# A scratch tensor between two stages is stored in another order of its rows

## The chip, the cores and the metric

The kernel runs on one core of one Trainium2 chip. The metric is the device time of one execution in microseconds (us), lower is better; it is given as the median of several runs. Engines are named as the profile names them: PE is TensorE (PEld its weight load), DVE VectorE, ACT ScalarE, POOL GpSimd, and SP the sync engine, which in this kernel issues all transfers.

## The reference, cut to what matters

The input is `x` of shape (8, 32, 128, 128) in float32. Four blocks are applied in a row, each to a normalized copy of `x` and added back. The change lies in the third of them, a "snake" convolution with nine taps whose sampling rows are shifted by learned offsets:

```
off = conv3x3(x, w_off) + b_off                 # 18 channels
off = tanh(group_norm(off, groups=9))
y_off = off[:, :9]                              # only these nine are used
up   = cumsum(y_off[:, 5:], axis=1)
down = cumsum(y_off[:, :4][:, ::-1], axis=1)[:, ::-1]
y = row + concat([down, 0, up]); x = column + tap - 4
out = relu(group_norm(einsum(bilinear_sample(x, y, x), w_dsc) + b_dsc))
```

The step offsets of the change's name are `tanh(...)` of these nine channels, for every image, row and column: 9 x 128 x 128 values of each image.

## The kernel before

The eight images are worked on in two groups of four (`g` = 0 and 1); with 32 channels each, a group fills the 128 partitions. For each group the stages run one after the other, and each stage is a block of its own that all engines enter together and leave together: `residual`, `snake_offsets`, `snake`, `residual` again, `dcn_offsets`, and the last block's `dcn_dense`. A stage's work starts only when every engine has ended the stage before, and `snake_offsets` ends only when SP has seen all its stores land.

**`snake_offsets`** computes the offsets into the tile `raw` (128 partitions, 4 images, 16 rows, 128 columns). PE runs the convolution, ACT empties the banks into `raw`, DVE gathers statistics, and after a short chain for the norm ACT applies tanh in place, one instruction for each image (L1188). In `raw`, partition 32q + 16·odd + ch holds channel ch, and in it row number k of an image is the image's row 8k + 2q + odd. So one partition holds every eighth row of four images, and its 16 rows of one image lie in a row, 8 KB of them.

SP stores `raw` to the scratch tensor `steps` in DRAM, 16 transfers for a group (L1165). The first eight are issued when tanh of images 0 and 1 is done, the other eight when that of images 2 and 3 is. Each takes nine partitions and two images, 144 KB. `steps` was laid out as channel, image, row, column, so that each row of 128 columns, 512 bytes, goes to an address of its own, eight rows on from the one before.

**`snake`** reads `steps` back in another arrangement. The picture is worked on in eight windows of 16 rows. For each window SP fills one of two tiles `rw` with four transfers of 64 KB (L1297): two ranges of four channels, and for each the upper and lower eight rows of the window, into 16 partitions each, which are 4 channels by 4 images. With the old layout each of the 16 partitions gets one run of 4 KB. Windows 0 and 1 are loaded at the start, window `win` + 2 when PE has spread the last block of window `win`. Behind those loads stand, in SP's own order, the stores of the stage's output (`pre`, L1309).

The start of `snake` is serial: POOL draws row numbers into `rw` (L1318), DVE turns them into positions and pads `xn` (L1499 to L1508), then SP issues the loads, and PE's first matmul (`broadcast`, L1369) waits for the four loads of window 0.

Of the kernel before, what the change touches and what calls it, by code (L numbers as in the profile page):

```python
# [7 lines left out]
F32 = mybir.dt.float32  # L8
# [6 lines left out]
B, C, H, W = 8, 32, 128, 128  # L15
P = 128
GI = P // C
NG = B // GI
# [1080 lines left out]
def restore(nc, k, xn, x3, g):  # L1099


    x3_v = x3.rearrange("(g b) c h w -> g (b c) h w", g=NG)[g]
    NU = 8
    UR = H // NU
    with ExitStack() as ctx:
        s = Space(nc, ctx, f"restore{g}")
        xg = s.sb("x", [P, H, W])
        ready = s.sem("ready")
        stored = s.sem("stored")
        block = ctx.enter_context(nc.Block())  # L1110

        @block.scalar
        def _(act):
            for u in range(NU):
                act.activation(xg[:, u * UR:(u + 1) * UR, :], xn[:, PAD + u * UR:PAD + (u + 1) * UR, PAD:PAD + W], ACT.Identity,
                               bias=k.mean[:, :], scale=k.std[:, :]).then_inc(ready, 1)

        @block.sync
        def _(sp):
            for u in range(NU):  # L1120
                sp.wait_ge(ready, u + 1)
                sp.dma_start(x3_v[:, u * UR:(u + 1) * UR, :], xg[:, u * UR:(u + 1) * UR, :]).then_inc(stored, 16)
            sp.wait_ge(stored, 16 * NU)


def snake_offsets(nc, k, xn, steps, g):
# [5 lines left out]
    with ExitStack() as ctx:  # L1132
        s = Space(nc, ctx, f"snakeoff{g}")
        conv = TileConv(s, xn, k.w_off2, 7, NU, 12, lambda u, q: 8 * UI * u + 2 * q, 8)
        raw = s.sb("raw", [P, GI, KR, W])
# [18 lines left out]
        stored = s.sem("stored")  # L1154
        block = ctx.enter_context(nc.Block())

        @block.sync
        def _(sp):
            for half in range(2):
                sp.wait_ge(tanh_ready, 2 * half + 2)  # L1160
                of = slice(2 * half, 2 * half + 2)
                for q in range(4):
                    for odd in range(2):
                        p0 = C * q + HC * odd
                        sp.dma_start(steps[:, of, 2 * q + odd::8, :], raw[p0:p0 + Y_CH, of, :, :]).then_inc(stored, 16)  # L1165
            sp.wait_ge(stored, 16 * 16)

        @block.tensor
# [52 lines left out]
SR, SW = 16, 32  # L1221
# [5 lines left out]
Y_CH = 9  # L1227
# [3 lines left out]
def snake(nc, k, xn, steps, pre, g):  # L1231
# [10 lines left out]
    with ExitStack() as ctx:  # L1242
        s = Space(nc, ctx, f"snake{g}")
        rw = [s.sb(f"rw{i}", [P, SR // 2, W]) for i in range(2)]
# [31 lines left out]
        stored = [s.sem(f"stored{i}") for i in range(2)]  # L1276
# [13 lines left out]
        @block.sync  # L1290
        def _(sp):
            def load(win):
                for tau, ch in ((0, 5), (1, 0)):
                    for rho in range(2):
                        r = 64 * tau + 32 * rho
                        h0 = win * SR + 8 * rho
                        sp.dma_start(rw[win % 2][r:r + 16, :, :], steps[ch:ch + 4, :, h0:h0 + 8, :].rearrange("c b h w -> (c b) h w")  # L1297
                                     ).then_inc(loaded[win % 2], 16)

            sp.wait_ge(padded, 2)  # L1300
            load(0)
            load(1)
            for win in range(NWIN):
                if win + 2 < NWIN:
                    sp.wait_ge(spread, 2 * NB * (win + 1))
                    load(win + 2)
                for i in range(NO):
                    sp.wait_ge(out_copied, win * NB + 2 * (i + 1))
                    sp.dma_start(pre[:, win * SR:(win + 1) * SR, i * OW:(i + 1) * OW], ob[i][:, :, :]).then_inc(stored[i], 16)  # L1309
            for i in range(NO):  # L1310
                sp.wait_ge(stored[i], 16 * NWIN)
# [1090 lines left out]
def build(nc, a, out):  # L2402
    x1 = nc.dram_tensor("x1", (B, C, H, W), F32).ap()
    x3 = nc.dram_tensor("x3", (B, C, H, W), F32).ap()
    pre = [nc.dram_tensor(f"pre{g}", (P, H, W), F32).ap() for g in range(NG)]
    offs = [nc.dram_tensor(f"offs{g}", (OFF_CH, GI, H, W), F32).ap() for g in range(NG)]
    by_row = nc.dram_tensor("by_row", (H, W, OFFS), F32).ap()
    steps = [nc.dram_tensor(f"steps{g}", (Y_CH, GI, H, W), F32).ap() for g in range(NG)]
    table = nc.dram_tensor("table", (GI * PX, C), F32).ap()
    with ExitStack() as ctx:  # L2410
        k = Kept(nc, ctx)
        with ExitStack() as gate_ctx:
            k.for_gate(nc, gate_ctx)
            make_weights(nc, a, k)
            make_tables(nc, k)
            blur(nc, a["x"], a["L0_conv_sigma"], x1)
            gate_conv(nc, k, x1)
            gate_scale(nc, k)
        xn = ctx.enter_context(nc.sbuf_tensor("xn", [P, HP, HP], F32))
        for g in range(NG):  # L2420
            x1_g = x1.rearrange("(g b) c h w -> g (b c) h w", g=NG)[g]
            residual(nc, k, x1_g, True, ACT.Silu, k.gate[:, g, 0:1], k.gate[:, g, 1:2], xn, g)
            snake_offsets(nc, k, xn, steps[g], g)
            snake(nc, k, xn, steps[g], pre[g], g)
            residual(nc, k, pre[g], False, ACT.Relu, k.snake_gn[:, 0:1], k.snake_gn[:, 1:2], xn, g)
            dcn_offsets(nc, k, xn, offs[g], g)
            dense = nc.values_load(k.dense[:, :], min_val=0, max_val=1)
            with nc.If(dense > 0):
                dcn_dense(nc, k, xn, offs[g], out, g)
            with nc.Else():  # L2430
                restore(nc, k, xn, x3, g)
                offsets_by_row(nc, k, offs[g], by_row, g)
                dcn_gather(nc, k, xn, by_row, table, x3, out, g)
# [40 lines left out]
```

## Time and profile before

| | us |
|---|---|
| median of 3 runs (3055.12 to 3060.22) | 3055.51 |
| the profiled execution: time | 3057.67 |
| the profiled execution: span | 3055.6 |
| group 0: first store of `steps` issued, to POOL's first work in `snake` | 615.65 to 644.89 |
| group 0: first load of `rw` issued, to PE's first matmul in `snake` | 652.16 to 656.20 |
| group 1: the same stretch of stores | 1896.28 to 1925.65 |
| group 1: the same stretch of loads | 1932.95 to 1936.97 |

Over the whole span PE is busy for 80%, DVE for 58%, ACT for 50% and POOL for 34%. These are means over stages that have different limits. The stage that the change touches is read by itself: between the last matmul of `snake_offsets` and the first of `snake`, PE does nothing. In the windows view, the "DMA share" is the mean busy share of the 16 DMA engines, so that share times 16 is a number of busy engines, and GB/s is what they moved.

### The profile page before, as it was taken

To read this page: it belongs to the slowest core of one execution; us is meant where nothing else is said; L and a number is where in the kernel's file an instruction comes from. 1 tells how busy PE (TensorE), PEld (TensorE's weight loads), DVE (VectorE), ACT (ScalarE), POOL (GpSimd) and SP (SyncE) were. 2 spreads that over 40 slices of the span, in tenths; PEclk is the share of its full clock that TensorE was granted. 3 is DMA by queue.
4 is the path that set the end of the run, shared out by engine and by line. 5 is a ranking of instruction groups with operands and counts; after the bars stand their busy time and mean duration, and the time that the engine had idled before them with its cause. 6 is when DMAs were issued, how large, how long until landed. Compare 5 with 4: busy or idle time off the path is not lost. (4 is left out here: it accounts for less than half of the span.)

```text
span 3055.6 us, 98677 instructions
## 1 busy us (share of the span) xinstructions
PE 2441.4 (80%) x44813; PEld 1586.9 (52%) x44813; DVE 1772.6 (58%) x2823; ACT 1530.8 (50%) x1757; POOL 1028.2 (34%) x740
## 2 busy tenths in 40 slices
PE   1774992839999748699999927599995669999998
PEld 0673441527777524355555515477773334555555
DVE  5894656235555464467677661455555535666765
ACT  1222544225555544466666642355555435766665
POOL 0331000035555200555555300455551015555552
PEclk7897996869999969699999958799997787999999
DMA  1577712011111212122221130111113121111221
GB/s 40 161 204 135 107 28 110 3 39 30 28 29 32 73 70 61 48 67 66 69 66 64 52 119 16 36 27 30 27 27 132 25 56 53 66 67 66 68 68 40
DMA packets 221258, 191.40 MB, mean 63 GB/s; under 512 B 77036, under 2 KB 171808, under 8 KB 220832
## 3 DMA queue, kind: packets, MB, share of 16 engines
q1 hardware_dynamic: 220832, 185.02, 22.2%
q8 instruction: 353, 5.78, 0.8%
q14 instruction: 73, 0.60, 0.1%
HBM read 119.96 MB, written 65.01 MB: 61 GB/s over the span
## 5 line engine op out<-in xcount | busy, mean ns | idle before, releaser
L2180 PE MATMUL dense_spread<-dense_cp,kept_spread_yx 32*128 32x512 f32 x2432 | 478.3, 665 | 76.0 <-DVE dense_cp L2339 62.8
L1461 ACT ACTIVATE snake_samp<-snake_s 128x1024 f32<-128x1024 f32 x320 | 321.1, 1023 | 300.7 <-PE snake_s L1391 300.6
L2359 DVE TENSOR_TENSOR dense_hat<-dense_spread,dense_hat 128x1024 f32<-128x1024 f32 x256 | 301.6, 1220 | 236.2 <-PE dense_spread L2180 236.2
L1524 DVE TENSOR_SCALAR snake_hat<-snake_spread 128x1024 f32<-128x1024 f32 x256 | 301.6, 1220 | 206.4 <-PE snake_spread L1369 206.4
L2284 ACT ACTIVATE dense_hat<-dense_spread 128x1024 f32<-128x1024 f32 x256 | 248.5, 1021 | 322.8 <-PE dense_spread L2180 318.5
L1391 PE MATMUL snake_s<-snake_hat,snake_xt 64*64 64x128 f32 x10240 | 338.7, 275 | 19.1 <-ACT snake_samp L1461 18.9
L2230 PEld LDWEIGHTS dense_s<-dense_hat,dense_xt 64*64 64x64 f32 x11264 | 267.9, 134 | 145.5 <-ACT dense_samp L2304 94.6
L2304 ACT ACTIVATE dense_samp<-dense_s 128x864 f32<-128x864 f32 (+1 forms) x384 | 299.3, 834 | 67.0 <-PE dense_s L2230 66.9
L1391 PEld LDWEIGHTS snake_s<-snake_hat,snake_xt 64*64 64x64 f32 x10240 | 286.6, 134 | 85.2 <-issue 42.1
L2230 PE MATMUL dense_s<-dense_hat,dense_xt 64*64 64x108 f32 x11264 | 308.8, 257 | 0.5
L2242 PE MATMUL dense_s<-dense_samp,kept_w_dcn 64*64 64x264 f32 x4608 | 284.9, 388 | 3.6 <-ACT dense_samp L2304 3.6
L2180 PEld LDWEIGHTS dense_spread<-dense_cp,kept_spread_yx 32*128 32x128 f32 x2432 | 161.7, 189 | 213.0 <-DVE dense_cp L2339 69.4
L670 PE MATMUL dcnoff_acc<-xn,kept_w_off 32*32 32x512 f32 x4608 | 177.9, 625 | 111.9 <-PEq L46 111.9
L1406 PE MATMUL snake_s<-snake_samp,kept_w_dsc 64*64 64x256 f32 x4096 | 247.5, 379 | 0.2
L2242 PEld LDWEIGHTS dense_s<-dense_samp,kept_w_dcn 64*64 64x64 f32 x4608 | 164.1, 133 | 160.5 <-ACT dense_samp L2304 52.3
L1369 PE MATMUL snake_spread<-snake_rw,kept_spread_y 32*128 32x256 f32 x2048 | 152.3, 413 | 102.8 <-DMA snake_rw<-steps 92.7
L1329 POOL TENSOR_TENSOR snake_step<-xn 128x1240 f32<-128x1240 f32 (+1 forms) x64 | 176.6, 2760 | 102.5 <-DVE snake_xt L1516 93.0
L670 PE MATMUL snakeoff_acc<-xn,kept_w_off 32*32 32x512 f32 x3072 | 119.8, 637 | 113.2 <-PEq L46 113.2
L1337 POOL TENSOR_TENSOR snake_xt<-snake_xt,kept_of_pair 128x1280 f32<-128x1280 f32 x64 | 148.5, 2321 | 162.6 <-ACT snake_xt L1455 162.6
L670 PEld LDWEIGHTS dcnoff_acc<-xn,kept_w_off 32*32 32x32 f32 x4608 | 109.2, 106 | 177.9 <-issue 148.1
L2339 DVE TENSOR_SCALAR dense_cp<-dense_cp,kept_clip 128x512 f32<-128x512 f32 (+1 forms) x192 | 173.6, 933 | 25.1 <-DMA dense_cp<-offs 25.1
L1406 PEld LDWEIGHTS snake_s<-snake_samp,kept_w_dsc 64*64 64x64 f32 x4096 | 147.5, 133 | 70.5 <-issue 21.2
(325 smaller groups left out, 3573.0 us busy)
## 6 DMA issues: line engine op xcount, KB each, us to landing
dense_cp<-offs SPq DMA_DIRECT2D x576, 56.0 KB
x<-blur_x SPq DMA_DIRECT2D x16, 1024.0 KB, 5.0
pre<-snake_ob SPq DMA_DIRECT2D x32, 512.0 KB, 4.2
out<-dense_xr SPq DMA_DIRECT2D x64, 256.0 KB, 3.1
gateconv_low<-x SPq DMA_DIRECT2D x24, 512.0 KB, 9.5
dense_cp<-offs SPq DMA_DIRECT2D x256, 48.0 KB
offs<-dcnoff_cm SPq DMA_DIRECT2D x64, 144.0 KB
residual0Silu_x<-x SPq DMA_DIRECT2D x16, 512.0 KB, 8.9
```

Source lines behind the costliest of these rows:

```text
L670: ins = pe.matmul(self.bank(n)[C * q:C * q + C, :], self.w[r, t, :], self.xn[r, r0:r0 + 3 * self.row_step + 1:self.row_step, PAD + dx - 1: ...
L1329: pool.tensor_tensor(step[:, :, 0:n].rearrange("p x q -> p q x"), xn[:, r0 + 1:r0 + 1 + n, c0:c0 + SU], xn[:, r0:r0 + n, c0:c0 + SU], ALU. ...
L1391: ins = pe.matmul(banks[64 * j:64 * j + 64, bp, m * P:(m + 1) * P], xt[u % 2][r, v, :, :].rearrange("p b c -> p (b c)"), strided(hat[u % 2 ...
L1406: ins = pe.matmul(banks[64 * bp:64 * bp + 64, to, 0:256], k.w_dsc[r, t, :], samp[u % 2][r, bp, m0:m0 + SW // 2, slot, :], start=False, sto ...
L1461: act.activation(samp[u % 2][:, :, i * MS:(i + 1) * MS, :, :].rearrange("p b m t h -> p b (m t h)"), sample_at(u, i)[:, :, :], ACT.Copy).t ...
L1524: ins = dve.tensor_scalar(strided(hat[u % 2][:, 0:1], GUARD + (4 * tau + 2 * half) * SW * SR, [[8, 2], [SW * SR, 2], [SR, SW], [1, 8]]), s ...
L2180: return pe.matmul(bank[:, :], k.spread_yx[r, kind, :], cp[u % 2][r, tile, :], start=True, stop=True)
L2230: ins = pe.matmul(strided(banks[64 * v:64 * v + 64, bp, 0:1], at * PW, [[2 * width, K2], [width, 2], [1, PW]]), xt[u % 2][r, 2 * n + v, :, ...
L2242: ins = pe.matmul(banks[64 * bp:64 * bp + 64, v, 0:2 * PC], k.w_dcn[r, t, r], samp[r, bp, SLOT[t], :, :].rearrange("p r x -> p (r x)"), st ...
L2284: act.activation(hat[u % 2][:, t:t + 2, :, 0:W].rearrange("p t r x -> p (t r) x"), p_hat[pair][:, :, :].rearrange("p t (r x) -> p (t r) x" ...
L2304: act.activation(samp[:, :, :, :, n0 * PW:(n0 + nn) * PW].rearrange("p b t r x -> p b (t r) x"), sample_at(u, i)[:, :, 0:nn * PN].rearrang ...
L2359: dve.tensor_tensor(h, p_hat[pair][:, :, :].rearrange("p t (r x) -> p (t r) x", x=W), h, ALU.mult).then_inc(main_ready, 1)
```

## The change

`steps` gets a fifth dimension: it is channel, image, row modulo 8, row divided by 8, column. With that, the 16 rows of an image that one partition of `raw` holds lie next to each other in DRAM, and a store writes two runs of 8 KB for each of its nine partitions, where it wrote 32 of 512 bytes. The eight rows of a window that one partition of `rw` wants then lie 8 KB apart, so that a load reads eight pieces of 512 bytes for each of its 16 partitions, where it read one run of 4 KB. The number of transfers, their bytes, their tiles, partitions, waits and order stay as they were; no other instruction moves on any engine.

```diff
@@ snake_offsets, SP
-                        sp.dma_start(steps[:, of, 2 * q + odd::8, :], raw[p0:p0 + Y_CH, of, :, :]).then_inc(stored, 16)
+                        sp.dma_start(steps[:, of, 2 * q + odd, :, :], raw[p0:p0 + Y_CH, of, :, :]).then_inc(stored, 16)
@@ snake, SP
-                        h0 = win * SR + 8 * rho
-                        sp.dma_start(rw[win % 2][r:r + 16, :, :], steps[ch:ch + 4, :, h0:h0 + 8, :].rearrange("c b h w -> (c b) h w")
+                        sp.dma_start(rw[win % 2][r:r + 16, :, :], steps[ch:ch + 4, :, :, 2 * win + rho, :].rearrange("c b h w -> (c b) h w")
@@ build
-    steps = [nc.dram_tensor(f"steps{g}", (Y_CH, GI, H, W), F32).ap() for g in range(NG)]
+    steps = [nc.dram_tensor(f"steps{g}", (Y_CH, GI, 8, H // 8, W), F32).ap() for g in range(NG)]
```

## Rows read from the trace of the kernel before

**Rows 1.** Timeline, group 0: start, us, engine, line, operation, count, idle before and releaser.

```profile
611.55 8.05 ACT L1188 ACTIVATE snakeoff_raw<-snakeoff_raw,snakeoff_coef 128x2048 f32<-128x2048 f32 x4
615.65 24.53 SPq L1165 DMA_DIRECT2D steps<-snakeoff_raw  x16
644.89 0.20 POOL L1316 MEMSET snake_hat<- 128x128 f32 x1 [151.23 <-POOLq L46]
...
656.20 2.09 PE L1369 MATMUL snake_spread<-snake_rw,kept_spread_y 32*128 32x256 f32 x16 [46.27 <-DMA snake_rw<-steps]
```

**Rows 2.** Timeline, group 1, the same stretch.

```profile
1896.28 24.50 SPq L1165 DMA_DIRECT2D steps<-snakeoff_raw  x16
1925.65 0.20 POOL L1316 MEMSET snake_hat<- 128x128 f32 x1 [149.24 <-POOLq L46]
1932.95 3.56 SPq L1297 DMA_DIRECT2D snake_rw<-steps  x8
...
1936.97 2.09 PE L1369 MATMUL snake_spread<-snake_rw,kept_spread_y 32*128 32x256 f32 x16 [46.41 <-DMA snake_rw<-steps]
```

**Rows 3.** Waits of SP's queue: line, for whom, us in total, times, longest.

```profile
SPq L1309 <- ACT snake_ob L1471: 519.0, 32, 23.7
SPq L1297 <- PE snake_spread L1369: 240.0, 12, 38.4
SPq L1132 <- DMA steps<-snakeoff_raw: 7.8, 2, 4.0
```

**Rows 4.** Windows: stretch, length, busy by engine, PEclk, DMA share, GB/s; stores of steps.

```profile
616.50:617.50 1.00, 0.00 (x0) 0.00 (x0) 0.00 (x0) 1.00 (x1) 0.00 (x0) 0.50 0.45 65
617.50:618.50 1.00, 0.00 (x0) 0.00 (x0) 0.00 (x0) 1.00 (x2) 0.00 (x0) 0.50 0.43 56
620.00:640.00 20.00, 0.00 (x0) 0.00 (x0) 0.00 (x0) 0.00 (x0) 0.00 (x0) 0.50 0.47 94
1898.50:1900.00 1.50, 0.00 (x0) 0.00 (x0) 0.00 (x0) 1.50 (x1) 0.00 (x0) 0.50 0.40 49
1900.00:1920.00 20.00, 0.00 (x0) 0.00 (x0) 0.00 (x0) 0.23 (x1) 0.00 (x0) 0.50 0.47 93
```

**Rows 5.** Windows: store of x1, load of residual, load of blur, load of gateconv.

```profile
103.00:106.00 3.00, 2.76 (x25) 2.57 (x24) 2.86 (x26) 1.20 (x2) 0.00 (x0) 1.00 1.02 290
500.00:508.00 8.00, 0.00 (x0) 0.00 (x0) 7.90 (x11) 5.50 (x5) 0.00 (x0) 0.50 1.03 414
76.00:80.00 4.00, 0.00 (x0) 0.00 (x0) 3.69 (x15) 0.00 (x0) 0.00 (x0) 0.50 1.06 291
265.00:269.00 4.00, 0.00 (x0) 0.00 (x0) 0.00 (x0) 0.00 (x0) 0.00 (x0) 0.50 1.26 178
```

**Rows 6.** Line L1165 in stretches of group 0: count, issue ns min/median/max, first and last start.

```profile
L1165 SPq DMA_DIRECT2D steps<-snakeoff_raw x2: 311/334/358, 615.7 to 616.0; - x2
L1165 SPq DMA_DIRECT2D steps<-snakeoff_raw x1: 2419/2419/2419, 616.4 to 616.4; - x1
L1165 SPq DMA_DIRECT2D steps<-snakeoff_raw x1: 2295/2295/2295, 618.9 to 618.9; - x1
L1165 SPq DMA_DIRECT2D steps<-snakeoff_raw x2: 1363/1496/1630, 621.2 to 622.6; - x2
```

**Rows 7.** Issues: line L1297's first four, its landing time, and other lines of SP.

```profile
L1297 SPq DMA_DIRECT2D snake_rw<-steps x4: 326/412/422, 652.2 to 653.5; - x4
DMA to landing us min/median/max: 2.0/2.4/3.3
L130 SPq DMA_DIRECT2D blur_x<-in_x x16: 684/692/3127, 67.4 to 221.3; - x16
```

**Rows 8.** Timeline of SP, group 0, the loads of windows 2 and 3 and the store behind.

```profile
694.37 1.69 SPq L1297 DMA_DIRECT2D snake_rw<-steps  x4
...
742.44 1.71 SPq L1297 DMA_DIRECT2D snake_rw<-steps  x4
749.75 0.38 SPq L1309 DMA_DIRECT2D pre<-snake_ob  x1
```

**Rows 9.** Page, section 2: packets of all transfers by size.

```profile
DMA packets 221258, 191.40 MB, mean 63 GB/s; under 512 B 77036, under 2 KB 171808, under 8 KB 220832
```

## The prediction

> **What bounds the kernel now.** I read the timeline of the stretch between the two stages first, since the change touches nothing else. In group 0, ACT's tanh starts at 611.55, SP issues the 16 stores from 615.65 on and is 24.53 us at it, POOL's first instruction of the next stage comes at 644.89, and PE's first matmul at 656.20, after 46.27 us of idleness that ended with the landing of the first loads [rows 1]. Group 1 shows the same to 0.2 us [rows 2]. Nothing lies beside this stretch: tanh ends at 619.60, and all engines meet before the next stage. So every microsecond of the stores, and of the first window's loads, is one of the kernel's time, once in each group. The stores' stretch is 644.89 - 615.65 = 29.24 us in group 0 and 29.37 in group 1. I take 2.0 us of it for what a transfer needs however small it is, by the shortest landing of a 64 KB load [rows 7]; 27.2 us are left, in which 16 x 144 KB = 2.36 MB move.
>
> Next, what sets these 27.2 us. SP's instruction isn't it: the first two issues take 0.31 and 0.36 us, the third 2.42 and the fourth 2.30, later ones 1.4 to 1.6 [rows 6]. An issue that gets longer once two stand before it is one that waits for room behind the engines that move the data. The windows show these engines: over 20 us the DMA share is 0.47 and the rate 94 GB/s [rows 4]. 0.47 x 16 = 7.5 engines are busy, where a transfer over all partitions keeps all 16 so [rows 5]; each store here has nine partitions, and it looks as if each has one engine. A busy engine moves 94 / 7.5 = 12.5 GB/s, which is 41 ns for 512 bytes.
>
> Is the 41 ns the price of short pieces? The store of `x1` consists of 512-byte pieces as well, from 128 partitions: 290 GB/s at a share of 1.02, so 17.8 GB/s for an engine, or 29 ns for a piece. The loads of `residual`, in pieces of 4 KB, give 414 / (1.03 x 16) = 25.1 GB/s, or 20.4 ns for 512 bytes [rows 5]. So of the 41 ns only about 8.4 (29 - 20.4) go with the size of the piece. The other 12 have another cause, which the size of the pieces doesn't explain. Two more rows say which: at the start, when all nine engines work on the same store, the rate is 56 to 65 GB/s in group 0 and 49 in group 1 [rows 4], little over half of what it is later; and the loads of `gateconv`, 512-byte pieces again but into 32 partitions, run at 178 GB/s on 16 engines, where those into 128 reach 291 [rows 5]. What is slow is many engines on few, neighbouring partitions. The change leaves that as it is.
>
> The Trainium skill has the rule (SBUF — State Buffer, section on the DMA port swizzle): four neighbouring partitions share one port of about 27 GB/s, and partitions 32 apart the same one. By it, a store's partitions 0 to 3 hold 64 KB behind one port, 2.4 us, whatever the run length; the third and fourth issue, 2.42 and 2.30 us, agree. By the page on DMA (DMA: Bandwidth & Descriptors, why small descriptors are slow), larger pieces alone should help; the two rules pull apart here, and rivals one and two below are what each would make alone.
>
> **The change part by part.** *Stores, 32 in all, 9216 pieces of 512 bytes that become 576 runs of 8 KB.* Bounds for a group's 27.2 us: if the price of sharing stays whole in each microsecond and the shorter processing hides behind it, nothing is gained. If the 8.4 ns leave every piece, 41 becomes 32.6 and the stretch 27.2 x 32.6 / 41 = 21.6 us, a gain of 5.6. An engine gains when it has its partitions to itself, and little when others hold it up; the rate of 94 against 56 at the start says that both occur. I take the middle, a gain of 2.8 us. No row shows an 8 KB run to or from these few partitions. SP's issue gets short for all stores, but SP only waits for the landings after it: 24.53 us of issue becomes a wait in L1132, which had 7.8 us for both groups [rows 3], and that is worth nothing by itself. Fixed time, the barrier and tanh stay.
>
> *Loads, 64 in all, 1024 runs that become 8192 pieces read.* Only window 0's four in each group stand on the path. Their issues are 0.33 to 0.42 us each, the landing 2.4 [rows 7]. On 16 engines, 64 KB in gathered pieces move at 291 GB/s by the load of `blur` [rows 5], 0.23 us, against 0.16 at 414; at 178 GB/s, by the load into 32 partitions, 0.37; at the worst rate in the stores' rows, 49 GB/s on nine engines, 87 on 16, 0.75. Up to 0.4 us each is hidden under the next one's issue, so the four cost 0.07 (the last one's own) to 4 x 0.35 = 1.4 us. Their issue may grow, too: the load of `blur` has three dimensions and takes 0.69 [rows 7], while the first stores, with the old three-dimensional form, take 0.31 to 0.36 [rows 6]. That adds 0 to 4 x 0.3 = 1.2. I take 0.4 us in all, near the low end, since the stores' form is the closer one. Upper end 2.6.
>
> *Loads of windows 2 to 7.* They are issued when the same tile's last block is spread, with a whole window between them and their use: those of 694.37 are followed by the next at 742.44, 48 us on [rows 8]. A load that is 1 us later is covered by that. Behind them on SP stands the store of `pre`, seven microseconds later at 749.75 [rows 8], and it waits for ACT anyway: 519 us in 32 waits [rows 3]. Nothing. If that cover were gone, it would be at most 12 x 1 us.
>
> PE's granted clock reads 0.50, the lower level of 1.2 GHz, throughout the stretch before [rows 4] and would after it too, as PE rests more than 40 us either way. Nothing.
>
> **Sum.** 2 x (-2.8 + 0.4) = -4.8 us. The profiled execution's span is 3055.6 and its own time 3057.67; the runs' median is 3055.51, so I put the sum on the median: 3050.7 us. The likeliest case's own range is 2 x (-5.6 + 0.1) = -11 to 2 x (0 + 2.6) = +5.2, which is 3044.5 to 3060.7.
>
> **The rivals.** *One: the short pieces were the price.* If long runs also end the sharing's loss, an engine moves 25.1 GB/s. Nine engines with 262 KB each need 10.4 us; with 7.5 of them busy as now, 12.6. That is 14.6 to 16.8 us less in each group, 29 to 34 in all, less 0.8 for the loads: 3022 to 3027, say 3025. For it: it is the plain reading of pieces sixteen times as long. Against: the store of `x1` has the same pieces at 29 ns, not 41 [rows 4, 5].
>
> *Two: engines in step.* With 512-byte pieces SP's queue is full after two stores and the engines drift apart over two stores, which take from different partitions; that drift is why 56 GB/s becomes 94 [rows 4]. If engines with only two long runs in each store stay in step, the start's pace holds for all 16: the third issue's 2.42 us x 16 = 38.7 us, 11.5 more than 27.2, in each group. With the loads +24: 3079 us. It decides if the rate of the first 2 us, not the later one, is what the stretch shows. For it: the start in both groups. Against: nothing ties the engines together once all stores are queued, and the pieces of one that is ahead go faster, which puts it further ahead.
>
> *Three: the drift gets better.* Since all eight stores of a half fit into the queue, the fastest engines run several stores ahead, and fewer meet on the same partitions. Two by two, at twice the start's 56 GB/s or somewhat more (112 to 140), the stretch is 17 to 21 us: 6 to 10 less in each group, 12 to 20 in all, 3036 to 3044, say 3040.
>
> *Four: the chip cuts runs into the same pieces.* Then the stores cost what they did and the loads 0.4 more in each group: 3056.3. The size of packets before is at most 4 KB, though transfers have longer contiguous runs on one side at least [rows 9], so a cut at some size is likely, but not at 512 bytes.
>
> **How the numbers follow.** The measurement can tell about 0.2%, 6.1 us: 3049.4 and 3061.6 are the limits. The likeliest case has 0.58: about 0.24 of it beyond 3049.4 on the fast side, 0.32 within, 0.02 beyond on the slow one. Rival one 0.13, rival two 0.10, rival three 0.14, rival four 0.05. Faster: 0.24 + 0.13 + 0.14 = 0.51; same: 0.32 + 0.05 = 0.37; slower: 0.02 + 0.10 = 0.12. The range leaves out the core of rivals one and two, 0.2 together with edges: 3029 to 3063.
>
> **What would show it.** Right: the stores' issues each take 0.3 to 0.5 us; the packets under 2 KB fall by some 9000; the stretch from the first store's issue to POOL's first instruction is 26 to 27 us, at about 100 to 105 GB/s, with the share still at 0.40 to 0.48; PE's first matmul comes 4.0 to 4.8 us after the first load's issue. Wrong: a stretch of 13 to 15 us with over 150 GB/s is rival one; one near 40 us at 50 to 65 GB/s throughout is rival two; 19 to 23 us with 112 GB/s and more is rival three; issues of stores still at 1.5 us and the same packets are rival four. A first matmul more than 7 us after the loads' issue would show the loads mis-sized.

## The result

The changed kernel takes 3044.82 us (median of 8 runs, 3040.64 to 3050.35) against 3055.53 for the kernel before (8 runs, 3053.13 to 3060.22). The ratio is 0.9965, with a 95% interval of 0.9954 to 0.9976: 10.7 us or 0.35% faster. The forecast was 3050.7 us, 4.8 us faster. The measured time lies in the stated range and on the side that had the largest chance, but the gain is a little over twice the forecast: it is 0.3 us inside the fast end of the likeliest case's own range, 3044.5.

The profiled execution has a span of 3045.4 us, 10.2 less than before. The timeline of the changed kernel, answering to [rows 1, 2], shows where these are (start, us, engine, line, operation, count, idle before and its releaser):

```profile
615.54 19.05 SPq L1165 DMA_DIRECT2D steps<-snakeoff_raw  x16
638.97 0.20 POOL L1315 MEMSET snake_hat<- 128x128 f32 x1 [145.44 <-POOLq L46]
...
646.24 5.29 SPq L1296 DMA_DIRECT2D snake_rw<-steps  x8
...
650.87 2.09 PE L1368 MATMUL snake_spread<-snake_rw,kept_spread_y 32*128 32x256 f32 x16 [41.05 <-DMA snake_rw<-steps]
...
1889.99 19.21 SPq L1165 DMA_DIRECT2D steps<-snakeoff_raw  x16
1913.61 0.20 POOL L1315 MEMSET snake_hat<- 128x128 f32 x1 [142.93 <-POOLq L46]
...
1920.90 5.12 SPq L1296 DMA_DIRECT2D snake_rw<-steps  x8
...
1925.67 2.09 PE L1368 MATMUL snake_spread<-snake_rw,kept_spread_y 32*128 32x256 f32 x16 [41.40 <-DMA snake_rw<-steps]
```

Two stretches serve from here on. The **store stretch** runs from the first store's issue to POOL's first instruction: 23.43 and 23.62 us, where it was 29.24 and 29.37. The **load stretch** runs from the first load's issue to PE's first matmul: 4.63 and 4.77 us, where it was 4.04 and 4.02. The four differences, -5.81, -5.75, +0.59 and +0.75, sum to -10.2 us, the whole difference of the spans. What lies between and behind them nets to nothing, though not piece by piece: from PE's first matmul in group 0 to tanh's start in group 1 it is 1.0 us less (1235.0 instead of 1236.0), and from PE's first matmul in group 1 to the end 1.1 us more (1119.7 instead of 1118.6). The change doesn't touch these stages, so a single difference of spans can't be trusted below about 1 us.

The windows of the changed kernel, in the same columns as [rows 4]:

```profile
617.50:618.50 1.00, 0.00 (x0) 0.00 (x0) 0.00 (x0) 1.00 (x1) 0.00 (x0) 0.50 0.47 57
620.00:634.00 14.00, 0.00 (x0) 0.00 (x0) 0.00 (x0) 0.00 (x0) 0.00 (x0) 0.50 0.46 119
1895.00:1909.00 14.00, 0.00 (x0) 0.00 (x0) 0.00 (x0) 0.00 (x0) 0.00 (x0) 0.50 0.48 121
```

As many engines are busy as before, 0.46 x 16 = 7.4, and each moves 16 GB/s instead of 12.5. The two transfers' own rows, store issues first, then the four loads on the path with the landing time of line L1296 (count, ns min/median/max, first and last start):

```profile
L1165 SPq DMA_DIRECT2D steps<-snakeoff_raw x2: 296/304/311, 615.5 to 615.9; - x2
L1165 SPq DMA_DIRECT2D steps<-snakeoff_raw x1: 1802/1802/1802, 616.2 to 616.2; - x1
```

```profile
L1296 SPq DMA_DIRECT2D snake_rw<-steps x4: 549/593/601, 646.2 to 648.1; - x4
DMA to landing us min/median/max: 2.5/2.7/3.9
```

And the page's line of packets, answering to [rows 9]:

```profile
DMA packets 219786, 191.40 MB, mean 63 GB/s; under 512 B 77036, under 2 KB 170784, under 8 KB 218784
```

Packets of 8 KB and more were 221258 - 220832 = 426 and are 1002: 576 more, two for each of nine partitions and 32 stores. So the 8 KB runs move as 8 KB. Packets under 2 KB fell by 1024, which is 9216 pieces of the stores less and 8192 pieces of the loads more.

### The profile page after: what moved, and what is told of

Read it like the earlier page. It is cut to its first block and busy times, and to the rows that moved or that the text cites. A ratio compares the mean times of both kernels' runs of the same rounds, so it can differ in the third digit from the quotient of the medians.

```text
span 3045.4 us, 98677 instructions
## 1 busy us (share of the span) xinstructions
PE 2440.8 (80%) x44813; PEld 1585.4 (52%) x44813; DVE 1772.7 (58%) x2823; ACT 1530.6 (50%) x1757; POOL 1027.5 (34%) x740
```

## What was tested

The prediction held that most of the 41 ns for 512 bytes came from four engines sharing one way out of SBUF, and that the piece's own price would leave only in part. Measured, the whole store stretch shrank as if the piece's price had left everywhere. Three questions follow. Is there such a shared way, or is it each engine's own pace, or DRAM? What do short pieces cost where the way is shared, and where it isn't? And what is each part of the change worth alone? Each profile in this section is one execution. The start of group 0's tanh lies anywhere from 608.9 to 611.6 us in them, and the two store stretches of one program differ by up to 1.0 us, in e8 by 1.7, so that verdicts rest on stretches and differences well above that; single times are given for completeness.

### Is the way out of SBUF shared

**e1_same_port** keeps the changed kernel's stores but orders them so that neighbours in the queue take from the same partitions or from those 32 away, and issues all of them after the fourth tanh:

```diff
+            sp.wait_ge(tanh_ready, 4)
+            for upper in range(2):
+                for odd in range(2):
+                    for half in range(2):
+                        of = slice(2 * half, 2 * half + 2)
+                        for q in (2 * upper, 2 * upper + 1):
```

> The changed kernel with its 16 stores of a group in another order, all issued after the fourth tanh: four stores from partitions 0 to 8 and 32 to 40, then four from 16 to 24 and 48 to 56, then the two sets 64 higher. Neighbours in the order then take from partitions that are 32 apart. Theory A (four engines that read four neighbouring partitions, or those 32 on, share one way out of SBUF): two stores in flight no longer help each other, a store takes 4 x 16 KB at about 27 GB/s = 2.4 us, 16 of them 38.5 us less the three places where the set changes; from the first issue to POOL's first instruction 37 to 41 us instead of 23.4. With the later start (4 us) a time of 3044.8 + 2 x (15 + 4) = about 3080 us. Theory B (each engine has a pace of its own, set by the pieces and by what lies in DRAM): the stretch stays at 23 to 24 us, the time is 3044.8 + 2 x 4 = about 3053.

Measured: 3082.39 us (before, on the same chip: 3052.59). The timeline and the window of e1:

```profile
617.97 32.05 SPq L1166 DMA_DIRECT2D steps<-snakeoff_raw  x16
656.41 0.20 POOL L1316 MEMSET snake_hat<- 128x128 f32 x1 [164.26 <-POOLq L46]
```

```profile
622.00:650.00 28.00, 0.00 (x0) 0.00 (x0) 0.00 (x0) 0.00 (x0) 0.00 (x0) 0.50 0.50 66
```

```profile
L1166 SPq DMA_DIRECT2D steps<-snakeoff_raw x32: 296/2298/2598, 618.0 to 1941.6; - x32
```

The store stretch is 38.44 us, in group 1 38.57 (1911.87 to 1950.44). The same bytes in the same runs in another order take 15 us longer in each group: theory A, and not a pace of each engine's own. The packets in the trace show the sharing directly. Of the first store's nine first packets of 8 KB, one takes 0.32 us and the other eight 1.00 to 1.27, up to four times as long; over the whole of group 0, 202 of 288 packets take over 1.0 us and 59 under 0.33. The trace doesn't name the engines, but all nine write to the same tensor in DRAM in the same pattern, which leaves the partition that they read from as what tells them apart. Eight engines at a quarter of the pace are two engines' worth: two ways for four partitions each, or one for eight that is twice as wide. No run here tells these two apart; the text goes on with four. On that count a store of 144 KB, which now takes SP 2.30 us (median issue, line L1166, the changes of set included), is 64 KB at 28.5 GB/s for four partitions. The Trainium skill (SBUF — State Buffer, the DMA port swizzle) gives about 27 GB/s for four such partitions, and puts partitions 32 apart on the same port; this run agrees with both, the rate to 5%.

**e2_sixteen** stores 16 partitions instead of nine, 4.2 MB a group instead of 2.36:

```diff
-                        sp.dma_start(steps[:, of, 2 * q + odd, :, :], raw[p0:p0 + Y_CH, of, :, :]).then_inc(stored, 16)
+                        sp.dma_start(steps[:, of, 2 * q + odd, :, :], raw[p0:p0 + HC, of, :, :]).then_inc(stored, 16)
...
-    steps = [nc.dram_tensor(f"steps{g}", (Y_CH, GI, 8, H // 8, W), F32).ap() for g in range(NG)]
+    steps = [nc.dram_tensor(f"steps{g}", (HC, GI, 8, H // 8, W), F32).ap() for g in range(NG)]
```

> The changed kernel with stores of 16 partitions instead of nine (the seven channels that nobody reads go along, and the DRAM tensor has room for them): 256 KB for each of the 32 stores. Theory A: a store's pace is that of partitions 0 to 3 on one way out; the others run beside it, so the stretch stays at 23.4 us within 1.5, at 195 GB/s and a DMA share of 0.8 to 0.95; time 3044.8 within 3. Theory B with a limit on the sum of bytes: 16/9 of 21.4 us is 38 us, stretch 40, time 3078. Theory B with a pace for each engine also keeps 23.4, so this run tells only the sum's limit from the others.

Measured: 3044.8 us, store stretches 23.76 and 23.78. The window of e2:

```profile
620.00:634.00 14.00, 0.00 (x0) 0.00 (x0) 0.00 (x0) 0.00 (x0) 0.00 (x0) 0.50 0.94 211
```

78% more bytes in the same time, at 211 GB/s instead of 119. The seven engines that came along ran beside the others for nothing. No limit on the sum of bytes bears on this stretch, and the share of 0.94 against 0.46 fits a store of nine partitions that runs on nine engines.

**e3_pitch** puts 512 bytes of gap behind each 8 KB in DRAM, so that channels are no longer a power of two apart:

```diff
-    steps = [nc.dram_tensor(f"steps{g}", (Y_CH, GI, 8, H // 8, W), F32).ap() for g in range(NG)]
+    steps = [nc.dram_tensor(f"steps{g}", (Y_CH, GI, 8, H // 8 + 1, W), F32).ap()[:, :, :, 0:H // 8, :] for g in range(NG)]
```

> The changed kernel with a gap of 512 bytes behind each 8 KB run in DRAM, so that a channel is 272 KB from the next instead of 256 KB. Theory A: nothing changes, the stretch stays at 23.4 within 0.7 us, time 3044.8 within 3. Theory C (nine engines write to addresses a power of two apart and meet in the same part of DRAM): the pieces get faster, the stretch falls to 14 to 18 us, time 3026 to 3034.

Measured: 3040.79 us, store stretches 24.09 and 23.50. The stretches are not shorter. That the channels lie a power of two apart in DRAM isn't the cause.

### What short pieces cost, shared and unshared

**e5_same_port_old** is the kernel before, with the order of e1, so the 512-byte pieces under the fullest sharing:

```diff
+                            sp.dma_start(steps[:, of, 2 * q + odd::8, :], raw[p0:p0 + Y_CH, of, :, :]).then_inc(stored, 16)
```

> The kernel before (512-byte pieces) with its 16 stores in the order of e1_same_port, all after the fourth tanh. With 8 KB runs that order took 38.4 us from first issue to POOL's first instruction. Theory A1, that of the prediction: where four engines share one way out, its bytes decide and the size of the pieces costs little; the stretch is 38.5 to 41 us. Theory A2: each piece costs the shared way time of its own, so that the price of short pieces is paid while shared as well; by the 49 to 56 GB/s with which the kernel before starts, 2.36 MB take 42 to 48 us, the stretch 44 to 50 us.

Measured: 3095.02 us (before: 3058.61). The timeline and window of e5:

```profile
619.14 37.81 SPq L1166 DMA_DIRECT2D steps<-snakeoff_raw  x16
664.45 0.20 POOL L1317 MEMSET snake_hat<- 128x128 f32 x1 [171.34 <-POOLq L46]
```

```profile
624.00:655.00 31.00, 0.00 (x0) 0.00 (x0) 0.00 (x0) 0.00 (x0) 0.00 (x0) 0.50 0.42 56
```

```profile
L1166 SPq DMA_DIRECT2D steps<-snakeoff_raw x32: 301/2706/3252, 619.1 to 1955.0; - x32
```

The stretch is 45.31 us, in group 1 45.09 (1919.37 to 1964.46), which is 6.7 longer than with 8 KB runs. A store's issue has a median of 2.71 us against 2.30: 0.41 us for 4 x 32 pieces through one way, 3.2 ns a piece, 12.8 ns from the view of one of the four engines. This is theory A2, and it refutes the step that the prediction rested on. A short piece costs time while the way is shared, too; it doesn't hide behind the sharing. Whether the way itself or each engine loses that time isn't shown.

**e4_whole** takes the sharing away: all 128 partitions and two images in one transfer, unused channels included, to a DRAM tensor that lies as the tile does.

```diff
-                for q in range(4):
-                    for odd in range(2):
-                        p0 = C * q + HC * odd
-                        sp.dma_start(steps[:, of, 2 * q + odd, :, :], raw[p0:p0 + Y_CH, of, :, :]).then_inc(stored, 16)
+                sp.dma_start(steps[:, of, :, :], raw[:, of, :, :]).then_inc(stored, 16)
...
-steps[ch:ch + 4, :, :, 2 * win + rho, :].rearrange("c b h w -> (c b) h w")
+steps.rearrange("(m c) b k w -> c b m k w", c=HC)[ch:ch + 4, :, :, 2 * win + rho, :].rearrange("c b m w -> (c b) m w")
...
-    steps = [nc.dram_tensor(f"steps{g}", (Y_CH, GI, 8, H // 8, W), F32).ap() for g in range(NG)]
+    steps = [nc.dram_tensor(f"steps{g}", (P, GI, H // 8, W), F32).ap() for g in range(NG)]
```

> The changed kernel with the whole tile stored as it lies in the partitions, 128 partitions and two images in one transfer of 2 MB, two transfers for a group, unused channels included; loads have the same 16 partitions of eight 512-byte pieces. 4.2 MB instead of 2.36. Theory A: 16 engines, each with partitions of its own, at 25 GB/s each: 10.5 us for both transfers, plus 2 of fixed cost: a stretch of 12.5 to 13.5 us instead of 23.4, time about 3024. Theory B with a limit on the sum of bytes: 40 us, time 3078.

Measured: 3022.95 us (before: 3052.59). The timeline and window of e4:

```profile
614.96 4.29 SPq L1162 DMA_DIRECT2D steps<-snakeoff_raw  x2
626.99 0.20 POOL L1312 MEMSET snake_hat<- 128x128 f32 x1 [133.99 <-POOLq L46]
```

```profile
618.00:624.00 6.00, 0.00 (x0) 0.00 (x0) 0.00 (x0) 0.90 (x1) 0.00 (x0) 0.50 1.03 437
```

12.03 us in group 0 and 12.04 in group 1, half of the changed kernel's stretch for 78% more bytes. The two images of a partition are one run of 16 KB here.

**e10_whole_pieces** is e4 with a gap of 512 bytes behind each 512 bytes in DRAM, so short pieces without sharing:

```diff
-    steps = [nc.dram_tensor(f"steps{g}", (P, GI, H // 8, W), F32).ap() for g in range(NG)]
+    steps = [nc.dram_tensor(f"steps{g}", (P, GI, H // 8, 2, W), F32).ap()[:, :, :, 0, :] for g in range(NG)]
```

> e4_whole (the whole tile in two transfers of 128 partitions, stretch 12.0 us) with a gap of 512 bytes behind each 512 bytes in DRAM, so that the stores are in 512-byte pieces again. It gives the price of the pieces where nothing is shared: 4.2 MB at the 290 GB/s of the store of x1 is 14.5 us, a stretch of 16.5 to 17 us. If the price of pieces only came with sharing, it would stay at 12 to 13 us.

Measured: 3029.78 us (before: 3058.61); store stretches 16.86 and 16.83. The window of e10:

```profile
616.00:626.00 10.00, 0.00 (x0) 0.00 (x0) 0.00 (x0) 0.90 (x1) 0.00 (x0) 0.50 1.03 288
```

437 GB/s become 288: 18.7 ns for 512 bytes on one of 16 engines become 28.4, so 9.7 ns for a piece. Beside the 12.8 ns under full sharing, short pieces cost no less where they share than where they don't, and the 8.7 ns or so that the change took off them (27.2 us less 5.8, in proportion 41 ns to 32.3) is of the same size. The part that sharing costs stayed: 41 - 28.4 = 12.6 ns for 512 bytes before the change, and 32.3 - 18.7 = 13.6 after it.

### The two parts of the change alone

**e6_run_loads** has the new layout and stores, but loads that read 4 KB runs; **e7_piece_loads** the old layout and stores, but loads of 512-byte pieces:

```diff
@@ e6, against the changed kernel
-steps[ch:ch + 4, :, :, 2 * win + rho, :].rearrange("c b h w -> (c b) h w")
+steps[ch:ch + 4, :, win, 8 * rho:8 * rho + 8, :].rearrange("c b h w -> (c b) h w")
@@ e7, against the kernel before
-steps[ch:ch + 4, :, h0:h0 + 8, :].rearrange("c b h w -> (c b) h w")
+steps[ch:ch + 4, :, 2 * win + rho::16, :].rearrange("c b h w -> (c b) h w")
```

> The changed kernel with loads that read runs of 4 KB from its new layout, as before the change; the rows that come are then not those of the window, so this leaves out the right choice of rows and tells the stores' part of the change alone. Stretch of the stores as in the changed kernel, 23.4 within 0.5 us; from the first load's issue to PE's first matmul 4.0 us as before the change, instead of 4.6 to 4.8. If the loads' time there comes from something else than the pieces (the later stores still in DRAM's queue), it stays at 4.6 to 4.8.

> The kernel before, old layout and old stores, with loads that read eight 512-byte pieces, 8 KB apart, for each partition; the rows are not those of the window, so this leaves out the right choice of rows and tells the loads' part alone. Stretch of the stores 29.2 to 29.4 us as before; from the first load's issue to PE's first matmul 4.6 to 4.8 us instead of 4.0, issues of 0.55 to 0.6 us; time 1 to 1.5 us above the kernel before, too little to be told in one run, so that the timeline decides.

Measured for e6: 3043.07 us; store stretches 23.53 and 24.57, load stretches 4.05 and 3.99. For e7: 3054.32 us; store stretches 29.29 and 29.49, load stretches 4.58 and 4.77 (before, for both: 3058.61). The issue of all 64 loads (line L1296), first of e6, then of e7:

```profile
L1296 SPq DMA_DIRECT2D snake_rw<-steps x64: 302/420/1946, 645.4 to 2202.5; - x64
```

```profile
L1296 SPq DMA_DIRECT2D snake_rw<-steps x64: 538/598/1717, 649.8 to 2214.6; - x64
```

Within the noise the parts are independent. The new stores alone give 5.7 and 4.8 us; e6's group 1 lies 0.7 us outside the expected 23.4 within 0.5, and why isn't known. The loads take back 0.5 to 0.8 us in each group with either form of store. Their issue is longer (0.60 us instead of 0.42), and that is nearly all of it: from the first load's issue to the fourth's it is 1.9 us in the changed kernel as in e7, where it was 1.3 (646.2 to 648.1, and 652.2 to 653.5 before [rows 7]), and from the fourth's issue to PE's first matmul it is 2.8 instead of 2.7. e7's single time is 4.3 us below that of before, where 1 to 1.5 us above was expected; this is below what one run can tell, and its timeline shows them.

### What is in flight together

**e8_two_queues** lets ACT's queue issue the eight stores from the upper 16 partitions of each 32:

```diff
+                    p0 = C * q + HC
+                    act.dma_start(steps[:, of, 2 * q + 1, :, :], raw[p0:p0 + Y_CH, of, :, :]).then_inc(stored, 16)
```

> The changed kernel with the eight stores from partitions 16, 48, 80 and 112 on issued by ACT's queue after its tanhs, the other eight by SP. Up to twice as many stores are in flight, from two sets of partitions. If sharing among four engines is the bound and each engine alternates between the queues, both sets stay busy all the time: 19.3 us for the data instead of 21.4, a stretch (first issue to POOL's first instruction) of 21 to 22.5 us; ACT's start four microseconds after SP's may cost half of that again. If a group of four engines is slowed by more stores in flight, it goes towards 38.4. Time 3041 to 3046.

Measured: 3042.11 us; store stretches 23.10 us (614.33 to 637.43) and 21.44 (1887.88 to 1909.32). The mean of 22.3 against 23.5 is a small step in the expected direction, and group 0 lies outside the expected 21 to 22.5. At 38.4 - 2.0 us for one set of partitions at a time, 18.2 us would be two sets kept busy without a break; the changed kernel's 21.4 was 3.2 above that. By this estimate rival three, a better drift, has at most some 3 us a group to give, and two queues brought 0.3 and 2.2 of it.

**e11_one_image** has twice as many stores of half the size:

```diff
+                        for b in (2 * half, 2 * half + 1):
+                            sp.dma_start(steps[:, b, 2 * q + odd, :, :], raw[p0:p0 + Y_CH, b, :, :]).then_inc(stored, 16)
```

> The changed kernel with 32 stores of one image (72 KB) in place of 16 of two (144 KB) in each group; same runs of 8 KB. It asks what lets the third store's issue wait. Theory T: SP has room for two transfers whatever their size; the third issue is long here too (about 0.9 us, half of 1.80), and engines can drift over 144 KB instead of 288 KB, so they stay in step longer: a stretch of 24 to 30 us instead of 23.4. Theory P: the room is counted in pieces or bytes; then at least four issues are short (0.3 us) and the stretch stays at 23.4 within 1 us.

Measured: 3052.13 us; store stretches 26.74 (613.28 to 640.02) and 27.08 (1893.09 to 1920.17). The issues are 0.29, 0.30, 0.51 and 1.24 us: the third waits a little, the fourth in full. That is neither theory: not two transfers whatever their size, and not room for pieces, of which these stores have as few as any. What SP's queue counts stays open. The time is clear, though: 3.4 us of the 5.8 are lost again. That engines stay in step longer when there is less work between two sets of partitions would explain it, and so would 0.2 us of its own for each of 16 more transfers; no run tells these apart.

### A version that is faster than both

**e9_whole_by_image** stores the whole tile by image, each as soon as its tanh is done; **e12_two_load_queues** adds that ACT issues two of the first window's four loads.

```diff
@@ e9, against e4
-                sp.dma_start(steps[:, of, :, :], raw[:, of, :, :]).then_inc(stored, 16)
+                sp.wait_ge(tanh_ready, b + 1)
+                sp.dma_start(steps[:, b, :, :], raw[:, b, :, :]).then_inc(stored, 16)
@@ e12, against e9
-            load(0)
+            load(0, ((0, 5),))
...
+            act.wait_ge(padded, 2)
+            for rho in range(2):
+                r = 64 + 32 * rho
+                act.dma_start(rw[0][r:r + 16, :, :], steps.rearrange("(m c) b k w -> c b m k w", c=HC)[0:4, :, :, rho, :].rearrange("c b m w -> (c b) m w")
+                              ).then_inc(loaded[0], 16)
```

> e4_whole (the whole tile, 128 partitions) with one transfer of 1 MB for each image, issued as soon as that image's tanh is done, the first two microseconds earlier than in e4_whole. Sharing theory: data flow 10.5 us from 614.4 on; from tanh's start to POOL's first instruction 14 to 14.5 us (16.1 in e4_whole, 27.5 in the changed kernel, 33.3 before). Against the kernel before 2 x (33.3 - 14.2 - 0.65 for the loads) = 37 us less: ratio 0.988, about 3018 us.

> e9_whole_by_image with two of the first window's four loads issued by ACT, which is idle then, the other two by SP at the same time. If the issues of 0.6 us in a row are what makes the loads slower since the change, PE's first matmul comes 3.4 to 3.7 us after the first load's issue instead of 4.6: 2 us off the time for both groups, about 3016. If the gathering of 512-byte pieces is the price, it stays at 4.3 to 4.6.

Measured for e9: 3017.36 us (median of 4), ratio to the kernel before 0.9874, interval 0.9858 to 0.9891. From tanh's start to POOL's first instruction it takes 14.34 and 14.64 us; the timeline of e9:

```profile
611.16 8.05 ACT L1184 ACTIVATE snakeoff_raw<-snakeoff_raw,snakeoff_coef 128x2048 f32<-128x2048 f32 x4
613.28 6.27 SPq L1161 DMA_DIRECT2D steps<-snakeoff_raw  x4
625.50 0.20 POOL L1311 MEMSET snake_hat<- 128x128 f32 x1 [132.19 <-POOLq L46]
```

For e12: 3014.64 us (median of 4), ratio 0.9868, interval 0.9852 to 0.9885. Its load stretches, 4.43 and 4.17 us against 4.58 and 4.64 in e9, give 0.6 us together. The issues of e9's first four loads, and the timeline of e12's group 1:

```profile
L1292 SPq DMA_DIRECT2D snake_rw<-steps x4: 331/422/430, 632.8 to 634.1; - x4
```

```profile
1890.43 2.75 SPq L1292 DMA_DIRECT2D snake_rw<-steps  x6
1890.44 0.84 ACTq L1473 DMA_DIRECT2D snake_rw<-steps  x2
...
1894.60 1.66 PE L1364 MATMUL snake_spread<-snake_rw,kept_spread_y 32*128 32x256 f32 x12 [27.60 <-DMA snake_rw<-steps]
```

This doesn't answer what it asked. With the tensor laid out as the tile, the issues of the loads take 0.42 us as before the change, not the 0.60 of the changed kernel, so that e9 has no long row of issues to shorten; yet its load stretch is as long as the changed kernel's. There the time from the fourth issue to PE's first matmul is 3.3 us, where it is 2.8 in the changed kernel, and with all four issued in the first 0.4 us (e12) it becomes 3.8 to 4.0. So for this layout the transfers themselves are most of the loads' extra time, while in the changed kernel it was their issue. The intervals of e9 and e12 overlap, and most of the 2.7 us between their medians isn't explained by what e12 changes.

## Why the prediction was right, and where it missed

**The bound.** Right. The stretch between the stages was read as serial, with everything in it on the path once in each group, and the four differences sum to the span's. That short pieces were not all of the 41 ns was right as well: with long runs throughout, e1 and e4 change the order and the partitions, and the stretch goes from 12 us (e4) to 38 (e1).

**The stores' term.** Mis-sized: -2.8 us a group, measured -5.8. The step that failed is "An engine gains when it has its partitions to itself, and little when others hold it up", by which the middle was taken between 0 and 5.6. e5 against e1 shows that a piece costs no less under sharing (12.8 ns) than on a lone engine (9.7), so that the whole 8.4 ns had to come off each of the 4608 pieces, and the upper end of the stated bounds, 5.6, was nearly the value. The halfway value had only the rates of 94 and 56 GB/s behind it, which say that both states occur and not what a piece costs in each. The rate at the start doesn't say it either: in the window of 617.50 to 618.50 the kernel before moved 56 GB/s [rows 4], and the changed kernel moves 57. Nor is the transfer time "whatever the run length" measured by the third and fourth issue, as the prediction read them: with 8 KB runs and the same partitions they fell from 2.42 and 2.30 us to 1.80 and 1.75.

**The loads' term.** +0.4 us a group, measured +0.6 and +0.75. The issue of the gathered form takes 0.60 us, nearer that of `blur`, 0.69 [rows 7], than the 0.33 to 0.42 of before, and the stores' first issues had suggested the latter. e6 and e7 agree. This miss and that of the stores' term have opposite signs, but it hides only about a tenth of the other. Later windows' loads cost nothing, as said.

**What was to be seen.** Three signs were wrong. SP's store issues did not shorten to 0.3 to 0.5 us: the third takes 1.80, the fourth 1.75, later ones 0.7 to 1.6. The picture of a queue that is full of pieces after two stores was wrong, since it is as full after two stores of 18 runs. The stretch was 23.4, not 26 to 27, at 119 GB/s, not 100 to 105. And the packets under 2 KB fell by 1024, as the sum had forgotten the loads' 8192 on the other side.

**The rivals.** One, pieces as the only price, would have been a stretch near 14 us; that is out, and e4 shows what it takes to get there. Two, engines in step throughout, was out in the changed kernel; e1 shows that state, and the price put on it, 38.7 us for the data, was 36.4. It does not come from long runs, but from neighbours in the queue that read the same partitions or those 32 away. Three was near in its number, 19 to 23 us and 112 GB/s or more, but not by its mechanism: the stores did not all fit into the queue, the share was the same, and each busy engine was faster. Four is out by the 576 packets of 8 KB. Its argument misread a row: packets before the change were not at most 4 KB, as 426 of them had 8 KB or more [rows 9].

## What to carry to other kernels

Read a transfer's rate per busy engine (GB/s over share times 16) and compare it with a transfer of the same piece size over all partitions; what is left over is sharing, and no layout in DRAM removes it. Here moving 78% more bytes in transfers from all 128 partitions took half the time of moving only what was needed from nine. When a cost has two parts and one goes, don't assume that the other hides it: measure the part in both states, or take its full price.

## What the runs showed of the hardware

Nine engines that read nine neighbouring partitions of SBUF, with neighbours in the queue on the same partitions or those 32 further on, get 66 GB/s together (e1), while 16 engines on 128 partitions get 437 (e4). Eight of the nine run at a quarter of the ninth's pace (8 KB in 1.27 us against 0.32, e1), which on a count of four partitions to a way, not shown by itself, is 28.5 GB/s for each way. The order of transfers in a queue is worth 15 us of 38 where neighbours in it use the same partitions (e1 against the changed kernel). A 512-byte piece costs 9.7 ns more than its share of a 16 KB run on an engine of its own (e10 against e4), and under sharing 12.8 ns more than its share of an 8 KB run, for each of four engines (e5 against e1). The issue of a load of 64 KB takes 0.60 us instead of 0.42 where it gathers eight pieces for each partition from DRAM (e7 against the kernel before), but 0.42 again from the tensor of e9, although it gathers there too.
